# Vision tower on one core: raw patches projected before their norm, and all second-half statistics ahead of the first router

## The edit

- The weights are transferred ahead of the pixels. VectorE scales them by the first norm's gain, TensorE sums their columns, and VectorE subtracts a 768th of that sum, so the mean of a patch drops out of its projection.
- Raw patches are gathered channel by channel (half by ScalarE, half by GpSimd), transposed and projected, with three partial sums in PSUM. VectorE's pixel statistics run beside this.
- The first norm's division is left out: the bias is multiplied by each token's standard deviation and added by a matmul, and the second norm's epsilon by its square.
- The two norms of the four pairs of tiles are interleaved on VectorE, with the copies of the weights between them on ScalarE.
- In the last stage the statistics and square roots of all four rounds precede the first router. Two fillers of three matmuls are dropped.
- Since tokens now lie in another order, the output is stored by 16 transfers, one an image, in place of four; the last two are issued by ScalarE.

```diff
-FEED_WARM_UP = 30
+FEED_WARM_UP = 16
+FEED_PIXELS = 8
 FEED_NORM = 5
-FEED_NARROW = 3
-FEED_BETWEEN = 3
...
-            keep_clock(pe, bank[6], FEED_NARROW)
...
-            keep_clock(pe, bank[5], FEED_BETWEEN)
...
         def second_act(act):
             first_q_copy(act, SECOND)
             first_k_copy(act, SECOND)
-            std_of(act, 2)
             second_v_copy(act, SECOND)
             copy_loraT(act, 1)
             first_exp(act, SECOND, 0)
             first_exp(act, SECOND, 1)
+            first_q_copy(act, SECOND + 1)
             first_exp(act, SECOND, 2)
-            std_of(act, 3)
-            first_q_copy(act, SECOND + 1)
             first_k_copy(act, SECOND + 1)
             second_v_copy(act, SECOND + 1)
...
+            def gather_patches(copy, c, a, i):
+                k = 2 * c + a
+                return copy(patches[:, w_half(i), k * P:(k + 1) * P].rearrange("p w (r s) -> p w r s", s=PATCH),
+                            pixels[:, c, BLOCKS * a:BLOCKS * (a + 1), w_half(i), :].rearrange("p r w s -> p w r s"))
...
+                    sp.dma_start(w_tok[:, :, :, :],
+                                 tok_W.rearrange("(a p c) m -> p a c m", a=2, c=CHANNELS)).then_inc(tok_w_loaded, 16)
                     for c in range(CHANNELS):
                         sp.dma_start(pixels[:, c, :, :, :].rearrange("p r w s -> p (r w s)"),
                                      x_channel(x, c)).then_inc(pix_loaded[c], 16)
-                    sp.dma_start(w_tok[:, :, :, :],
-                                 tok_W.rearrange("(a p c) m -> p a c m", a=2, c=CHANNELS)).then_inc(tok_w_loaded, 16)
+                    sp.dma_start(ln2_g[:, :], row(tok_ln2_g)).then_inc(ln2_rows_loaded, 16)
+                    sp.dma_start(ln2_b[:, :], row(tok_ln2_b)).then_inc(ln2_rows_loaded, 16)
...
+                    for c in range(CHANNELS):
+                        pool.wait_ge(pix_loaded[c], 16)
+                        for i in range(2):
+                            gather_patches(pool.tensor_copy, c, 1, i).then_inc(patches_by_pool, 1)
...
+                    dve.wait_ge(tok_w_loaded, 3 * 16)
+                    weights = w_tok_g[:, :, :, :].rearrange("p a c m -> p (a c) m")
+                    dve.tensor_tensor(weights, w_tok[:, :, :, :].rearrange("p a c m -> p (a c) m"),
+                                      ln1_g[:, :, :].rearrange("p a c -> p (a c)").unsqueeze(2)
+                                      .to_broadcast([P, CHUNKS, DIM]), ALU.mult).then_inc(w_scaled, 1)
...
-                    for w in range(GRID):
-                        last = dve.bn_aggr(mean_var[:, w, :], pix_stats[:, w, :])
-                    last.then_inc(var_ready, 1)
-
...
-                    def inverse_std(n, tiles):
-
-                        dve.wait_ge(std_ready, n)
-                        chain(dve.reciprocal(rstd[:, tiles], std[:, tiles]))
-
-                    inverse_std(1, slice(0, GRID))
-                    for w in range(GRID):
-                        dve.tensor_scalar(patches[:, w, :].rearrange("p (a s) -> p a s", s=PATCH),
-                                          pixels[:, :, :, w, :].rearrange("p c r s -> p (c r) s"),
-                                          mean_var[:, w, 0:1], rstd[:, w:w + 1], ALU.subtract, ALU.mult)\
-                            .then_inc(patch_ready, 1)
...
+                    dve.wait_ge(column_sums_ready, 1)
+                    dve.wait_ge(w_scaled, 1)
+                    dve.scalar_tensor_tensor(out=weights, in0=bank[6][:, 0:DIM].unsqueeze(1).to_broadcast([P, CHUNKS, DIM]),
+                                             scalar=-1.0 / PIXELS, in1=weights, op0=ALU.mult, op1=ALU.add)\
+                        .then_inc(w_centred, 1)
...
+                    pixel_stats(0)
+                    pixel_stats(1)
+                    chain(pixel_stats(2))
+                    for w in range(GRID):
+                        last = dve.bn_aggr(pixel_mean_var[:, w, :], pix_stats[:, w, :])
+                    last.then_inc(pixel_var_ready, 1)
+                    dve.wait_ge(pixel_std_ready, 1)
+                    for j in range(PAIRS_OF_TILES):
+                        cube = [P, QUAD, GRID, GRID]
+                        dve.tensor_tensor(token_std[:, QUAD * j:QUAD * (j + 1), :, :],
+                                          ident[:, QUAD * GRID * j:QUAD * GRID * (j + 1)]
+                                          .rearrange("p (b h) -> p b h", h=GRID).unsqueeze(2).to_broadcast(cube),
+                                          pixel_std[:, :].unsqueeze(1).unsqueeze(3).to_broadcast(cube), ALU.mult)\
+                            .then_inc(token_std_ready, 1)
...
+                    def projected_stats(j):
+                        dve.wait_ge(tok_ready, j + 1)
+                        stds = token_bank(j)[:, 2 * DIM:2 * DIM + 2]
+                        dve.tensor_copy(shift[:, pair(j)], stds)
+                        for w in (2 * j, 2 * j + 1):
+                            last = dve.bn_stats(stats[:, w, :], projected_tokens(w))
                         chain(last)
+                        dve.scalar_tensor_tensor(out=eps_tok[:, pair(j)], in0=shift[:, pair(j)], scalar=EPS,
+                                                 in1=shift[:, pair(j)], op0=ALU.mult, op1=ALU.mult)
+                        for w in (2 * j, 2 * j + 1):
                             last = dve.bn_aggr(mean_var[:, w, :], stats[:, w, :])
                         last.then_inc(var_ready, 1)
...
+                    projected_stats(0)
+                    projected_stats(1)
+                    dve.wait_ge(ln2_rows_loaded, 2 * 16)
+                    token_norm(0)
+                    projected_stats(2)
+                    token_norm(1)
+                    token_shift(0)
+                    projected_stats(3)
+                    token_norm(2)
+                    token_shift(1)
+                    token_norm(3)
+                    token_shift(2)
+                    token_shift(3)
...
+                    def evacuate(c, a, i):
+                        act.wait_ge(patchT_ready, 4 * c + 2 * a + i + 1)
+                        act.copy(patchesT[:, 2 * c + a, :, w_half(i), :],
+                                 patch_bank(a, i)[:, :].rearrange("p (w b h) -> p b w h", w=4, h=GRID))\
+                            .then_inc(patchT_copied, 1)
...
+                    for c in range(CHANNELS):
+                        act.wait_ge(pix_loaded[c], 16)
+                        for i in range(2):
+                            gather_patches(act.copy, c, 0, i).then_inc(patches_by_act, 1)
+                        for a in range(2):
+                            for i in range(2):
+                                evacuate(c, a, i)
+                    act.wait_ge(pixel_var_ready, 1)
+                    act.activation(pixel_std[:, :], pixel_mean_var[:, :, 1], ACT.Sqrt, bias=eps[:, :])\
+                        .then_inc(pixel_std_ready, 1)
+
+                    std_of_projected(0)
+                    std_of_projected(1)
+                    weights(0, 4)
+                    std_of_tokens(0)
+                    std_of_projected(2)
+                    weights(4, 9)
+                    std_of_tokens(1)
+                    normalise(0)
+                    std_of_projected(3)
+                    copy_tokensT(0)
+                    weights(9, 12)
+                    std_of_tokens(2)
+                    normalise(1)
+                    copy_tokensT(1)
+                    weights(12, 14)
+                    std_of_tokens(3)
+                    normalise(2)
+                    normalise(3)
+                    copy_tokensT(2)
+                    copy_tokensT(3)
...
+                    pe.wait_ge(one_ready, 1)
+                    pe.wait_ge(w_scaled, 1)
+                    for k in range(CHUNKS):
+                        t = pe.matmul(bank[6][:, 0:DIM], one[:, :].to_broadcast([P, P]), w_tok_g[:, k % 2, k // 2, :],
+                                      start=(k == 0), stop=(k == CHUNKS - 1))
+                    t.then_inc(column_sums_ready, 1)
...
+                    keep_clock(pe, bank[0], FEED_PIXELS)
...
+                    def project_bias(j):
+                        pe.wait_ge(token_std_ready, j + 1)
+                        for w in range(2):
+                            image = 2 * (2 * j + w)
+                            stds = token_std[:, image:image + 2, :, :].rearrange("p b w h -> p (b w h)")
+                            pe.matmul(token_bank(j)[:, w * DIM:(w + 1) * DIM], stds, tok_bias[:, :], start=False, stop=False)
+                            t = pe.matmul(token_bank(j)[:, 2 * DIM + w:2 * DIM + w + 1], stds, one[:, :],
+                                          start=False, stop=(w == 1))
                         t.then_inc(tok_ready, 1)
...
+                    transpose_channel(0)
+                    project_channel(0, 0)
+                    project_channel(0, 1)
+                    transpose_channel(1)
```

(172 more changed lines are left out.)

44 lines of the change are left out of this document (6 added, 38 removed).

## The program it belongs to

```python
p = img2patches(x, 16, 16)                  # x (16, 3, 128, 128) -> (16, 64, 768)
h = layernorm(p, ln1_g, ln1_b)              # over 768 pixel values
h = einsum('bsd,dm->bsm', h, W) + b         # W (768, 192)
h = layernorm(h, ln2_g, ln2_b)              # over 192
h = h + attn(_layernorm(h))                 # landmark attention, 12 heads, 6 inverse iterations
h = h + ffn(_layernorm(h))                  # router of 8 experts (top 2), low-rank update of q, k, v, attention
```

## Baseline

| | |
|---|---|
| Time, median of 3 runs | 295.04 us (293.54 to 296.38) |
| Time of the profiled execution / its span | 293.37 us / 291.6 us |
| Busy: PE, DVE, ACT, POOL | 84%, 64%, 55%, 17% of the span |
| Mean granted TensorE clock | 0.941 of full speed |
| Granted clock, 15 to 22 / 22 to 35 / 35 to 60 / 60 to 75 us | 0.50 / 0.80 / 1.00 / 0.54 |
| VectorE busy, 45 to 60 us | 12.39 of 15.00 us |
| First matmul of the attention on the chain | 67.94 us |

### Its profile

How to read it: one execution, slowest core, us unless ns; L and a number is a source line. 1 busy time by engine, 2 the same in 40 slices (tenths; PEclk the granted TensorE clock), 3 DMA queues, 4 the chain that set the end, 5 groups by cost and what they waited for, 6 DMA issues and landing times.

```text
span 291.6 us, 15374 instructions
## 1 busy us (share of the span) xinstructions
PE 244.5 (84%) x7044; PEld 208.5 (71%) x7044; DVE 187.7 (64%) x442; ACT 161.5 (55%) x325; POOL 48.9 (17%) x55
## 2 busy tenths in 40 slices
PE   6508679867978996877799999999999998999984
PEld 2207479854756775766799999999997776887873
DVE  1469118850377859463588898888865587577870
ACT  1003922672565756153588778888724386583851
POOL 2002001210067183010000000000212013240440
PEclk9956999965899999599999999999999999999999
DMA  7999000000000000000000000000000000000011
GB/s 150 225 259 159 5 2 1 2 1 0 2 0 2 4 2 3 3 2 4 3 0 0 0 0 0 0 1 0 0 4 2 0 3 0 3 2 2 2 54 57
DMA packets 9696, 7.03 MB, mean 24 GB/s; under 512 B 5689, under 2 KB 9025, under 8 KB 9282
## 3 DMA queue, kind: packets, MB, share of 16 engines
q1 hardware_dynamic: 8256, 6.10, 9.8%
q10 hardware_dynamic: 1410, 0.50, 0.9%
HBM read 5.82 MB, written 0.79 MB: 23 GB/s over the span
## 4 chain that ended last, share of the span: by engine, by line
PE 46%; ACT 13%; DVE 12%; issue 4%; DVEq 0%
PE bank L1326 13%; PE bank L217 5%; PE bank L1330 5%; ACT square L1403 3%; ACT resid L1409 3%; PE bank L540 3%; PE bank L568 2%; DVE row_max L353 2%; PE bank L319 2%; PE bank L250 2%; DVE step L1444 2%; PE bank L283 2%; DVE expd L355 2%; PE bank L587 2%; PE bank L234 2%
## 5 line engine op out<-in xcount | busy, mean ns | idle before, releaser
L1330 PE MATMUL bank<-step,square 64*64 64x64 f32 x2400 | 75.7, 219 | 3.1 <-issue 3.1
L1330 PEld LDWEIGHTS bank<-step,square 64*64 64x64 f32 x2400 | 72.9, 135 | 3.6 <-issue 3.4
L1326 PE MATMUL bank<-resid 64*64 64x64 f32 x2304 | 72.4, 219 | 2.8 <-ACT resid L1409 2.0
L1326 PEld LDWEIGHTS bank<-resid 64*64 64x64 f32 x2304 | 70.3, 135 | 4.4 <-issue 4.2
L1444 DVE SCALAR_TENSOR_TENSOR step<-resid,square 128x512 f32<-128x512 f32 x72 | 50.7, 706 | 18.4 <-ACT square L1403 18.2
L1403 ACT COPY square<-bank 128x512 f32<-128x512 f32 x72 | 43.1, 599 | 18.8 <-PE bank L1326 18.8
L375 POOL TENSOR_TENSOR probs<-expd,row_inv 128x512 f32<-128x512 f32 x21 | 21.4, 1042 | 46.1 <-DVE row_inv L367 46.1
L1409 ACT ACTIVATE resid<-bank 128x512 f32<-128x512 f32 x46 | 28.4, 617 | 0.7 <-PE bank L1330 0.4
L353 DVE TENSOR_REDUCE row_max<-bank 128x8 f32<-128x512 f32 x24 | 16.4, 683 | 15.9 <-PE bank L250 15.9
L217 PE MATMUL bank<-yT,wT 96*96 96x256 f32 x64 | 18.2, 447 | 2.2 <-PEq L1093 1.9
L1054 PE MATMUL bank<-w_tok_g,resid 128*128 128x192 f32 x96 | 16.0, 327 | 1.9 <-ACT resid L986 1.9
(11 more groups left out here) (147 smaller groups left out, 421.8 us busy)
## 6 DMA issues: line engine op xcount, KB each, us to landing
pixels<-in_x_dram SPq DMA_DIRECT2D x3, 1024.0 KB, 12.6
out_dram<-y SPq DMA_DIRECT2D x4, 192.0 KB, 2.2
w_tok<-in_L_tok_W_dram SPq DMA_DIRECT2D x1, 576.0 KB, 18.4
qkv_raw<-in_L_attn_w_qkv_dram SPq DMA_DIRECT2D x1, 432.0 KB, 19.7
qkv_raw<-in_L_ffn_W_qkv_dram SPq DMA_DIRECT2D x1, 432.0 KB
b_raw<-in_L_ffn_B_lora_dram SPq DMA_DIRECT2D x6, 48.0 KB
proj_raw<-in_L_attn_w_proj_dram SPq DMA_DIRECT2D x1, 144.0 KB, 20.1
proj_raw<-in_L_ffn_W_proj_dram SPq DMA_DIRECT2D x1, 144.0 KB
```

The lines of the kernel that those rows point to most:

```text
L1326: t = pe.matmul(square_bank(k)[halves[e], at], r, r, start=True, stop=True)
L1330: t = pe.matmul(power_bank(k)[halves[1 - e], at], square[halves[e], o, n, :], step[halves[e], o, n, :], start=True, stop=True)
```

## Expected

The prediction saw the serial token stage bounded first by the way from last pixels to first projection, then by VectorE's norm of four pairs. It summed 295 - 18 (token stage) - 2.5 (last stage with stores) to about 274.5 us, range 269 to 281.

## On the chip

Run time went down by 4.2%.

The kernel takes 282.61 us (281.3 to 283.22) against 295.01 us (293.54 to 296.38) before: a ratio of 0.9575, with a 95% interval of 0.9514 to 0.9635. The profiled execution took 282.02 us with a span of 280.0 us. The forecast was 274.5 us, range 269 to 281: the direction was right, the gain was overestimated.

The account below looks back on a forecast made before the run.

Parts of the forecast that it names:

- 18 us in the token stage: Token stage before the attention: the attention would start near 50 us, 18 us earlier than 67.94 us.
- 2.5 in the last stage with the stores: Last stage: about 3 us saved on square-root table loads, less 0.5 to 1 us for added statistics and 16 stores.
- The main cause of the gain: Token stage: a shorter way from the last pixels to the first projection, first pair some 15 us earlier than 42.9.
- The first pair: Token stage: last channel lands at 21.3 us, then about 4.5 and 1.5 us of work; pair ready near 27.5 us.
- Four pairs should take about 18 us rather than 21: VectorE's norms in the token stage: no bias addition and interleaving that hides ScalarE waits cut 21 us to about 18.
- About 3 us: Last stage: two square-root table loads, 1.28 us each, leave the chain with their square roots and waits, saving about 3 us.
- The stores: Last stage: the 16 stores, with two additional statistics before the router, give back 0.5 to 1 us.
- The clock: Start of the attention: still at half clock because TensorE idles through the norms, so its 7.09 us stay.
- The feared half clock in the projection: Token projection: TensorE at half clock, called the likelier loss, some 3 to 5 us.

## Review

### Why the prediction was right in direction and wrong in size

The forecast was 274.5 us, 20.5 less than before: 18 us in the token stage and 2.5 in the last stage with the stores. Measured were 282.61 us, 12.4 less. In the traces the token stage gave 14.33 us, and the last stage and the end, rather than giving 2.5, cost 2.28.

**The main cause of the gain was foreseen and is shown.** Raw patches need no mean and no deviation, so each channel is gathered, transposed and projected while the others still arrive. TensorE's first transposes run at 13.28 us in place of 25.60, the first projected pair reaches VectorE at 28.67 us in place of 42.92, and the attention starts 14.33 us earlier. With only the wait for all channels' statistics put back, and TensorE's clock kept up, the attention starts at 65.52 us and the kernel is as slow as before (ratio 1.000, interval 0.995 to 1.005).

**The first pair was sized nearly right, by errors that cancel in part.** The forecast added up the landing of the last channel (21.3 us), its gathers and evacuations (4.5 us), and the square root, bias and remaining products (1.5 us), and said 27.5 us; it came at 28.67. The last channel is there by 19.64 us, and GpSimd's strided copies take 0.59 us each rather than 1.0. But ScalarE takes up the last channel only at 21.34 us, behind the evacuations of the channel before, and ends its last evacuation at 25.82, 6.2 us after the landing; the rest takes 2.85 us. The path was another one, too: TensorE works without a gap from 16.11 us to the first pair, while the forecast followed the copies of ScalarE and GpSimd. The square root does not hold the pair: the first pair's standard deviations are ready by 26.5 us, and the bias matmuls start at 27.48, right behind the products.

**"Four pairs should take about 18 us rather than 21" failed; this is the largest mis-sized term of the token stage.** They take 21.18 us, as before (20.99). The forecast took VectorE for the pace of the pairs, but TensorE paces them. What is left for a pair behind the last transposes is eight products of 128x192 in fp32. The trace shows them as 16 records, 2.85 us, so 0.356 us a product, and the bias matmuls bring it to 3.7 us between the first two pairs (28.67 to 32.37); in the second interval four groups of weight transposes bring it to 4.65. The Trainium skill, page "FP8 and Floating Point Precision", section "TensorE Precision Notes", says that a true fp32 product takes four passes through the array. The trace's 0.356 us comes near that: at 2.4 GHz four times 192 columns would be 0.32 us (an estimate by that page). With the second channel's products left out, a third of all, the four pairs take 17.97 us, what the forecast had for VectorE alone, and the attention starts at 50.34 us, 3.27 us earlier and about where the forecast had put it. So TensorE's products are worth the 3.2 us by which this term was wrong.

A second wait shows in the trace but was not tried: VectorE has the last pair's variance at 47.19 us, while ScalarE, in program order, takes its square root at 49.16, behind a copy that waited for transposes at a lowered clock (0.69 in 45 to 50 us) and two weight copies. VectorE waits 2.06 us for it.

**"About 3 us" for two square-root table loads that leave the chain failed in sign; with the stores this is the larger part of the miss.** The loads were on the chain before, and four of six loads are indeed gone, but the stage up to the last sum is 0.62 us longer. The first router's exponential needs its own table; this load waits until all four square roots are through, and the exponential starts 1.66 us later, counted from the last copy of the inverse (9.68 against 8.02 us). Of these, 0.59 us come with the second copy of transposed tokens (213.25 us), which itself is later, and 1.06 us with the two additional square roots between that copy and the load. Of the 1.66 us, 1.0 us comes back up to the last sum, in place of the 3 us forecast: without the later loads the chain runs over TensorE's matmuls from 226.45 to 248.66 us. With the old order put back, the first stretch is 8.02 us again and the stage 0.63 us shorter. The Trainium skill, page "ScalarE: Activation LUTs", section "What ACT_TABLE_LOAD costs", gives 1283 ns for a load and 1380 ns more for a drain at every switch to another set of functions. This trace has the 1.28 us but no drain: the load starts 0.02 us after the last square root ends (214.89 to 214.91), the exponential 0.02 us after the load. Counting loads is not the same as following which of them the next consumer waits for.

**The stores were named but sized too small.** Together with the added statistics they were given 0.5 to 1 us. They alone cost 1.66 us: SyncE takes 0.65 us for each (13 in 8.40 us), has not done with the images of the round before when the last sum ends at 275.96 and issues until 277.79, and ScalarE's two end at 278.01. With four stores the end again comes 2.38 us after the last sum.

**The clock went as said where it counted.** The first matmuls of the attention still take 7.11 us near half clock (granted 0.56 in 45 to 60 us). The feared half clock in the projection did not come: 1.00 from 15 to 35 us, with TensorE busy, where before it was 0.50 from 15 to 22 us, with TensorE idle for most of it.

Added up by the rows: -14.33 in the token stage, +0.45 in the first attention and the inverse, +0.62 in the last stage, +1.66 at the end, -11.6 us of span. The cause of the +0.45 stays open.

### What to carry to other kernels

Where a norm stands between a load and a linear projection, projecting the raw data and correcting behind it lets the engines work while the load is still running; here that alone was worth about the whole gain of 12 us. Once a wait is gone, add up each engine's work in that stretch again: the engine that had idled (TensorE) set the new pace. Before counting a removed table load as a gain or a split store as free, follow the next consumer: square roots moved ahead of the first exponential cost more (1.66 us) than four loads fewer gave back (1.0 us), and sixteen stores in place of four ended 1.66 us later.

### What was not expected of the hardware

- Gathers in runs of 16 elements cost ScalarE and GpSimd the same here: 1.17 us for two copies of 128x512 fp32 on either (0.59 us each), while one tensor-tensor multiplication of that size on GpSimd takes 1.04 us.
- A store of one image (48 KB) took SyncE 0.60 us to issue (median of 14), ScalarE 1.36 us for its first and 0.62 us for its second; before, a store of four times the bytes (192 KB) took SyncE 0.39 us (median of 4).
- The granted clock stayed at 1.00 through the pixel stage with 16 + 8 filler matmuls and real work between them; before, with 30 fillers and a wait of TensorE of 10.13 us for the weights, it fell to 0.50 (15 to 22 us).
